# Attention in units of one head and 512 queries, with the second LayerNorm inside its last steps

## The edit

The attention loop goes over 64 units of one head and 512 queries, each of four steps. A step has four tiles of 128 keys against the same 512 queries for the exps, and still one tile of 128 queries for the maxima, now 7 tiles ahead and reduced in two halves of 1,024 keys. PV of one key tile is four matmuls of 128 queries each, every one in its own 32 columns of the array, 16 matmuls a step in place of four. The three parts of a unit's maxima are made on GpSimd and transposed on VectorE, and the sums of PV are transposed and inverted on VectorE and applied on GpSimd for each unit; TensorE's transposes for both are gone. Maxima and exps read the same operands. Before the loop the keys are projected and split ahead of the queries, and the first head's operands are copied inside SBUF. Statistics, scaling and transposes of the second LayerNorm for the first three blocks of 512 rows are put into the last seven steps, and the routing is done in two halves, the second among the experts of the second block.

```diff
-SHIFT_ROW = 96
-SCORE_ROWS = SHIFT_ROW
-LEAD = 3
-PRO = NT + LEAD
+SHIFT_ROW = ROWS
+ROWS_E = ROWS + SPLITS
+MINUS_ONES = float(np.array([0xBF80BF80], np.uint32).view(np.float32)[0])
+
+UNIT = 4
+UNITS = H * NB
+STEPS = H * NT
 PAIR = 2 * NT
-EB, MB, ACC, AUX = 0, 3, 6, 7
+PAIR_UNITS = 2 * NB
+PRO = 7
+PQ = PAIR * NB
+EB, MB, ACC = 0, 3, 7
 RING = 3
-WIDE = 6
-PRO_OFF = 2
-EARLY = 5
-FIRST_MAX = ([(m, 0) for m in range(EARLY)] + [(m, 2) for m in range(EARLY)] +
-             [(m, j) for m in range(EARLY, PRO) for j in (0, 2)])
-LONE = (2 * NT - PRO) * NB
-POOL_RESTS = 6
-ZT2 = 4
-DOWN = (4, 5, 7, 6)
-PSLOTS = 4
-MOPS = 4
+WIDE = 4
...
+            def first_keys(n):
+
+                col = slice(n * BANK, (n + 1) * BANK)
+                for r in range(SPLITS):
+                    dst = qk_k[r * BLOCK:(r + 1) * BLOCK, 0, col]
+                    sp.dma_start(dst, parts[0:HD, 1, :, col]).then_inc(keys0, 16)
...
+                for cc in range(TPB):
+                    sp.dma_start(rows[:, :, cc, :], mTs[32 * cc:32 * cc + SPLITS * TPB, e, :]).then_inc(shift[e], 16)
...
+            def split_max(unit, ul):
+
+                e = ul % 2
+                pool.wait_ge(max_ok, unit + 1)
+                if not isinstance(unit, int) or unit >= 2:
+                    pool.wait_ge(mT_ok, unit - 1)
+                nc.gpsimd.tensor_tensor(m_split[:, e, 0:UNIT], m_max[:, e, :], zeros[:], ALU.add).then_inc(m_chain, 1)
...
+            def add_context(unit, h, j, e):
+
+                pool.wait_ge(rs_ok, unit + 1)
+                sums = ctxT[:, e, :].rearrange("p (b d) -> p b d", d=32)
+                nc.gpsimd.tensor_tensor(ctx_n[:], sums[:, :, 0:HD], rs[:, e, :].unsqueeze(2).broadcast_to([P, TPB, HD]),
+                                        ALU.mult).then_inc(n_ok, 1)
+                pool.wait_ge(n_ok, unit + 1)
+                xs = x_sb[:, j * TPB:(j + 1) * TPB, head_columns(h)]
+                nc.gpsimd.tensor_tensor(xs, xs, ctx_n[:], ALU.add).then_inc(x1_ok, 1)
...
+            def reduce_half(tile, mu, half):
+
+                bank = MB + 2 * half
+                dve.wait_ge(m_full, NB * tile + 2 * half + 2)
+                nc.vector.tensor_reduce(m_part[:, mu // UNIT % 2, mu % UNIT, half:half + 1],
+                                        ps[:, bank:bank + 2, :].rearrange("p a n -> p (a n)"),
+                                        AX_X, ALU.max).then_inc(m_done, 1)
+
+            def combine_max(unit, ul):
+
+                e = ul % 2
+                dve.wait_ge(m_done, 2 * UNIT * (unit + 1))
+                nc.vector.tensor_tensor(m_max[:, e, :], m_part[:, e, :, 0], m_part[:, e, :, 1],
+                                        ALU.max).then_inc(max_ok, 1)
+
+            def transpose_max(unit, ul, visits):
+
+                e = ul % 2
+                dve.wait_ge(m_ready, unit + 1)
+                if visits is not None:
+                    dve.wait_ge(shift[e], SHIFT * visits)
+                nc.vector.transpose(mTs[:, e, :], m_split[:, e, :]).then_inc(mT_ok, 1)
+
+            def transpose_context(unit, e, used):
+
+                dve.wait_ge(pv_done, UNIT * (unit + 1))
+                if used:
+                    dve.wait_ge(x1_ok, unit - 1)
+                nc.vector.transpose(ctxT[:, e, :], ps[:, ACC, 0:P]).then_inc(ctxT_ok, 1)
...
+                    mu = k + PRO
+                    unit, ul = PAIR_UNITS * p + k // UNIT, k // UNIT
+                    before = k % UNIT == 1 and not (first and ul == 0)
+                    after = not last or ul + 1 < PAIR_UNITS
+                    do_max = not last or mu < PAIR
+                    if before:
+                        transpose_context(unit - 1, (ul + 1) % 2, not first or ul >= 3)
+                    if do_max:
+                        reduce_half(PAIR * p + mu, mu, 0)
+                    if before:
+                        invert_sums(unit - 1, (ul + 1) % 2)
+                    if do_max:
+                        reduce_half(PAIR * p + mu, mu, 1)
+                    if k % UNIT == 0 and after:
+                        combine_max(unit + 1, ul + 1)
+                    if k % UNIT == 1 and after:
+                        visits = NB * p + (ul + 1) // 2
+                        transpose_max(unit + 1, ul + 1, None if first and ul == 0 else visits)
+                    if last and k == 25:
+                        second_statistics(0)
+                    if last and k == 26:
+                        second_statistics(1)
+                    if last and k == 27:
+                        second_standard(0)
+                        second_standard(1)
+                    if last and k == 29:
+                        second_norm(0)
+                    if last and k == 30:
+                        second_norm(1)
+                        second_statistics(2)
+                    if last and k == 31:
+                        second_standard(2)
+                        route_logits(0)
+                        second_norm(2)
...
+            route_sigmoid(0)
+            transpose_context(UNITS - 1, 1, True)
+            invert_sums(UNITS - 1, 1)
+            route_zone(0)
+            second_statistics(3)
+            hidden(0)
+            second_standard(3)
+            hidden(1)
+            second_norm(3)
+            route_best(0, 6, 10)
+            hidden(2)
+            route_logits(1)
+            route_second(0)
             hidden(3)
+            route_weights(0)
...
+                if n == E:
+                    route_sigmoid(1)
+                if n == E + 1:
+                    route_zone(1)
+                if n == E + 2:
+                    route_best(1, 6, 10)
+                if n == E + 3:
+                    route_second(1)
+                if n == E + 4:
+                    route_weights(1)
...
-            def values(step, k):
-
-                b = (k // NT) % 2
-                kt = k % NT
-                pe.wait_ge(p_done, (step + 1) * NB)
-                for j in range(NB):
-                    last = mm(ps[32 * j:32 * j + 32, ACC, :], v_head[:, b, kt, :],
-                              probs[:, k % PSLOTS, j * BANK:(j + 1) * BANK], start=(kt == 0), stop=(kt == NT - 1))
-                last.then_inc(pv_done, 1)
...
+            for tile in range(PRO):
+                if tile == UNIT:
+                    pe.wait_ge(query0_rest, SPLITS * (NB - 1) * 16)
+                for i in range(NB):
+                    score(tile, tile, i)
...
+            def context(p, k, first=False):
+
+                b, g, step = k // NT % 2, k % UNIT, PAIR * p + k
+                if k % NT == 0:
+                    pe.wait_ge(vh_ok, 2 * p + b + 1)
+                if g == 0 and not (first and k == 0):
+                    pe.wait_ge(ctxT_ok, PAIR_UNITS * p + k // UNIT)
+                pe.wait_ge(p_done, NB * (step + 1))
+                for i in range(UNIT):
+                    kt = UNIT * g + i
+                    slot = probs[:, (NB * k + i) % PSLOTS, :].rearrange("p (b c q) -> p c b q", b=TPB, c=TPB)
+                    for cc in range(TPB):
+                        last = mm(ps[32 * cc:32 * cc + 32, ACC, 0:P].rearrange("p (b q) -> p b q", b=TPB),
+                                  v_head[:, b, kt, :], slot[:, cc], start=(kt == 0), stop=(kt == NT - 1))
+                last.then_inc(pv_done, 1)
...
+                        mm(ps[:, exp_bank(q, last), :], qk_k[0:ROWS_E, b, kt * P:(kt + 1) * P],
+                           qk_q[0:ROWS_E, b, j * BANK:(j + 1) * BANK], start=True, stop=True).then_inc(s_full, 1)
                         if do_max:
-                            score((m // NT) % 2, m % NT, j, q,
-                                  PRO * NB if first and q < RING else (p * PAIR + PRO) * NB + previous(q) + 1)
-                    if k == 0:
-                        if not first:
-                            values(p * PAIR - 1, PAIR - 1)
-                    else:
-                        if (k - 1) % NT == 0:
-                            pe.wait_ge(vh_ok, 2 * p + b + 1)
-                            if not first or b == 1:
-                                pe.wait_ge(cx_ok, 2 * p + b)
-                        values(p * PAIR + k - 1, k - 1)
-                    if k % NT == 2 and not (first and k == 2):
-                        sums_transpose(2 * p + b - 1)
+                            score(PAIR * p + mu, mu, i)
+                    if k > 0:
+                        context(p, k - 1, first)
+                    elif not first:
+                        context(p - 1, PAIR - 1)
+                    if last and k == 28:
+                        second_transpose(0)
+                    if last and k == 29:
+                        second_transpose(1)
+                    if last and k == 30:
+                        logits(0)
+                        logits(1)
+                    if last and k == 31:
+                        second_transpose(2)
...
```

(309 more changed lines are left out.)

708 lines of the change are left out of this document (293 added, 415 removed).

## The computation

```python
x = L0_attn_hidden_states                      # (1, 2048, 128)
h = _layernorm(x) * (1 + ca) + sa
# attention: H = 16 heads, HD = 8
q = h @ Wq + bq; k = h @ Wk + bk; v = h @ Wv + bv
q = q * cos_pos + _rotate_half_interleaved(q) * sin_pos
k = k * cos_pos + _rotate_half_interleaved(k) * sin_pos
scores = jnp.einsum('bhqd,bhkd->bhqk', q, k) / jnp.sqrt(HD)
probs = jax.nn.softmax(scores, axis=-1)
x = x + ga * jnp.einsum('bhqk,bhkd->bhqd', probs, v)
h = _layernorm(x) * (1 + cb) + sb
# feed-forward: E = 8 experts of 128, mixed by routing weights
weights = _routing_weights(h, Wr, temperature)
gate = jnp.einsum('btd,edi->beti', h, Wg)
up = jnp.einsum('btd,edi->beti', h, Wu)
e_out = jnp.einsum('beti,eid->betd', _silu(gate) * up, Wd)
x = x + gb * jnp.einsum('bte,betd->btd', weights, e_out)
```

## Where the time went without the edit

| | before |
|---|---|
| median of 3 runs | 932.7 us (932.36 to 932.99) |
| profiled execution, span | 932.9 us |
| TensorE busy | 890.1 us (95%) |
| weight loads busy (overlap) | 307.5 us (33%) |
| VectorE busy | 761.9 us (82%) |
| ScalarE busy | 584.6 us (63%) |
| GpSimd busy | 67.6 us (7%) |
| first reduction of maxima on the chain | 53.41 us |
| first PV starts | 103.46 us |
| last PV on the chain starts | 821.26 us |
| first matmul of the experts starts | 839.60 us |
| granted clock from 60 to 97 us / from 130 to 820 us | 0.50 / 1.00 |

### One profiled run, no edit

How to read it: one execution, slowest core, us unless ns; L and a number is a source line. 1 busy time by engine, 2 the same in 40 slices (tenths; PEclk the granted TensorE clock), 3 DMA queues, 4 the chain that set the end, 5 groups by cost and what they waited for, 6 DMA issues and landing times.

```text
span 932.9 us, 16668 instructions
## 1 busy us (share of the span) xinstructions
PE 890.1 (95%) x4712; PEld 307.5 (33%) x4712; DVE 761.9 (82%) x1433; ACT 584.6 (63%) x1139; POOL 67.6 (7%) x99
## 2 busy tenths in 40 slices
PE   6678999999999999999999999999999999969998
PEld 4311233233323233333333323233333332244665
DVE  4999888888888888888888888888888885038666
ACT  3400577777777777777777777777777778952221
POOL 4880000000000000000000000000000000020000
PEclk9955899999999999999999999999999999979999
DMA  5360201010202010102010101010101010000000
GB/s 166 125 155 1 52 1 52 1 52 2 52 1 51 0 51 1 51 1 51 1 51 5 46 5 46 7 44 8 43 13 38 1 26 2 1 1 0 12 12 24
DMA packets 19762, 29.15 MB, mean 31 GB/s; under 512 B 3782, under 2 KB 14664, under 8 KB 19472
## 3 DMA queue, kind: packets, MB, share of 16 engines
q1 hardware_dynamic: 18428, 25.90, 10.6%
q10 hardware_dynamic: 1300, 2.82, 0.9%
HBM read 24.32 MB, written 4.19 MB: 31 GB/s over the span
## 4 chain that ended last, share of the span: by engine, by line
PE 85%; DVE 6%; issue 5%; ACT 3%; DMA 0%; POOL 0%; DVEq 0%; ACTq 0%
PE ps L906 26%; PE ps L932 25%; PE ps L862 23%; PE ps L994 3%; ACT probs L488 3%; PE ps L984 2%; PE ps L985 2%; PE ps L875 1%; DVE m_part L683 1%; PE ps L975 1%; DVE probs L607 1%; DVE probs L610 1%; DVE probs L612 1%; DVE stats L551 0%; DMA x_sb<-_attn_hidden_states_dram 0%
## 5 line engine op out<-in xcount | busy, mean ns | idle before, releaser
L638 DVE TENSOR_REDUCE m_part<-ps 128x1 f32<-128x512 f32 x948 | 593.3, 683 | 82.5 <-PE ps L862 81.7
L488 ACT ACTIVATE probs<-ps 128x512 f32<-128x512 f32 x1024 | 529.4, 604 | 185.6 <-PE ps L932 185.4
L932 PE MATMUL ps<-e_q,e_k 128*128 128x512 bf16 x1024 | 383.1, 383 | 1.3 <-issue 1.3
L862 PE MATMUL ps<-m_k,m_q 96*128 96x512 bf16 x948 | 362.0, 382 | 0.5 <-DVE m_part L683 0.5
L906 PE MATMUL ps<-probs,v_head 128*32 128x512 f32 x2048 | 272.8, 605 | 0.7 <-ACT probs L488 0.6
L932 PEld LDWEIGHTS ps<-e_q,e_k 128*128 128x128 bf16 x1024 | 98.5, 98 | 294.0 <-ACT probs L488 205.5
L862 PEld LDWEIGHTS ps<-m_k,m_q 96*128 96x128 bf16 x948 | 92.5, 98 | 105.0 <-DVE m_part L638 47.1
L906 PEld LDWEIGHTS ps<-probs,v_head 128*32 128x32 f32 x2048 | 40.3, 108 | 93.4 <-ACT probs L488 87.6
L520 ACT ACTIVATE probs<-ps 128x512 f32<-128x512 f32 x32 | 19.1, 597 | 63.5 <-PE ps L985 63.5
L891 PE MATMUL ps<-m_k,m_q 96*128 96x512 bf16 x76 | 38.9, 621 | 15.9 <-DMA m_k<-qk_split_scratch 9.8
L375 POOL COPY v_head<-v_sb 128x128 f32 (+1 forms) x16 | 4.6, 290 | 562.4 <-PE ps L906 562.3
(11 more groups left out here) (128 smaller groups left out, 301.1 us busy)
## 6 DMA issues: line engine op xcount, KB each, us to landing
m_q<-qk_split_scratch SPq DMA_DIRECT2D x48, 96.0 KB
e_q<-qk_split_scratch SPq DMA_DIRECT2D x48, 96.0 KB
e_k<-qk_split_scratch SPq DMA_DIRECT2D x48, 96.0 KB
m_k<-qk_split_scratch SPq DMA_DIRECT2D x45, 96.0 KB
qk_split_scratch<-parts SPq DMA_DIRECT2D x8, 384.0 KB, 2.8
x_sb<-_attn_hidden_states_dram SPq DMA_DIRECT2D x4, 256.0 KB, 5.0
probs<-in_cos_dram ACTq DMA_DIRECT2D x1, 1024.0 KB, 6.6
probs<-in_sin_dram ACTq DMA_DIRECT2D x1, 1024.0 KB, 8.5
```

The source lines that it names most:

```text
L488: nc.scalar.activation(probs[:, k % PSLOTS, j * BANK:(j + 1) * BANK], ps[:, exp_bank(q, last), :], ACT.Exp, scale=SCALE).then_inc(p_done, 1)
L638: nc.vector.tensor_reduce(m_part[:, b, k % NT, j:j + 1], ps[:, MB + (before + j) % RING, :], AX_X, ALU.max).then_inc(m_done, 1)
L862: mm(ps[:, MB + n % RING, :], m_q[0:SCORE_ROWS, b, k * P:(k + 1) * P], m_k[0:SCORE_ROWS, b, j * BANK:(j + 1) * BANK], start=True, stop=Tru ...
L932: mm(ps[:, exp_bank(q, last), :], e_k[:, b, (k % NT) * P:(k % NT + 1) * P], e_q[:, b, j * BANK:(j + 1) * BANK], start=True, stop=True).the ...
```

## Timing with the edit

Slower: a run takes 1.4% more time than it did.

The kernel after takes 946.1 us (945.04 to 946.58, 4 runs) against 932.5 us before, a ratio of 1.0138 with a 95% interval of 1.0123 to 1.0152: 13.6 us slower.

A forecast was written before the change was run, and what follows sets the result against it. TensorE was taken to bound the attention loop, VectorE's reductions the stretch before it and ScalarE the last 19 steps; savings less added costs came to 50 us, giving 883, plus 12 for starts: 895 us, range 868 to 965.

The forecast's parts named there:

- what PV in small matmuls costs: Attention loop, PV in 128-query matmuls: stays near 1 us a step with perfect overlap in four column groups, plus 12 us for starts.
- the 32 records: PV on TensorE: 32 matmul records per step for 8, with the same columns, at 27 to 31 ns a record.
- their starts: Starts of the small PV matmuls in the attention loop: 0.05 us per step allowed, 12 us in all.
- the strongest way to a slower kernel: Small PV matmuls or loads overlap badly: 50 ns a record, PV 1.6 us, near 1,030 us; slower was given 0.29.
- 94 ns a record for the logits: Logits, bound by loads of 128 columns, take 94 ns a record, so a 32-column load some 24 ns.
- Maxima 7 tiles ahead in place of 19: Before the loop: 12 of 19 tiles reduced ahead leave, 29 us, and about 7 us more ahead of them.
- 29 us by reductions left out: VectorE before the loop: 24 double reductions of 1.22 us leave, 29 us saved.
- 7 us by an earlier start: Ahead of the first reductions: about 7 us saved, as keys go straight from SBUF and the gate chain shrinks.
- 10 us back for twelve more steps with maxima: Attention loop: twelve more steps carry maxima at 2.83 instead of 1.97 us, 10 us lost.
- 12 us for TensorE's transposes: Attention loop: TensorE's transposes of sums and shifts go, about 0.05 us per step, 12 us saved in all.
- The tail: Last exp to first expert matmul, 18 us: second LayerNorm of 12 tiles moves into the last steps, perhaps 12 us won.

## Looking back

### Why the prediction was wrong

**The main cause.** TensorE's loop body grew from 394 matmuls to 768, because PV is made of 16 matmuls a step in place of four, and at each jump back its code had to be loaded again. That is more than all of the slowdown. Each of the five jumps back left TensorE idle for 3.8 us, behind which the granted clock was 0.50 in place of 1.00 for one or two steps. A pair of heads took 99.3 us on average where 32 steps of 2.86 are 91.5, and the five jumps together lost 37.7 us. With only TensorE's loop written out as straight code the kernel took 909.2 us in place of 946.1, and is then faster than before (a ratio of 0.973). With only the PV matmuls cut in four in the kernel before, it took 962.5 us in place of 932.5 and had the same five idle pieces. Writing out the loop of the kernel before changed nothing (932.5 us).

The Trainium skill states the mechanism in "Runtime: NRT & Kernel Launch", Instruction fetch mechanics: instructions are loaded ahead in order, and a taken branch to a place outside the current window of two pages makes the engine wait for a DMA. On the wait the runs agree: from 200 to 700 us the instruction queue moved 66 packets with the jumps and TensorE idled, 55 packets as straight code and it never idled, and 4 with the small body. On the size they agree with neither of its figures. By the same section of the Trainium skill TensorE holds 128 KiB, or 2,048 instructions, and the window is two pages of 256. As an estimate from the records (a bf16 matmul leaves one record and one weight load, an fp32 one two of each) a body with PV in pieces of 256 queries has 266 x 2 + 256 x 4, about 1,560 instructions, fewer than the 2,048; the run took 956.9 us and had five idle pieces of 2.7 to 3.9 us. The body before has about 1,040, more than the 512 of two pages, and was not loaded again (4 packets in 500 us). The measurement decides: about 1,040 stay, and about 1,560 don't.

**The step that failed: what PV in small matmuls costs.** The prediction priced the 32 records by their time in the array, allowed 0.05 us a step for their starts, and named slow records as the strongest way to a slower kernel. In the array they cost even less: PV took 1.01 us against 0.99, and a step 2.86 us where 2.83 had been read and 2.85 is the measured spacing before, so the starts came to some 4 us and not 12. Their cost as code was left out altogether; it was not in the sum, in the range or in the case for a slower kernel. The missing term is 37 us by the two medians (946.1 less 909.2). One term behind the price was read without its clock: the prediction takes 94 ns a record for the logits and scales the load of 32 columns from it, but the row has 1.51 us for 8 records, 189 ns each, at a granted clock of 0.50. At a clock of 1.00 the logits of the kernel after, with its loop written out, take 101 ns a record (8 in 0.81 us), so the price was little off.

**Maxima 7 tiles ahead in place of 19: right in direction, 7 us too large.** The first PV was to come 36 us sooner, 29 us by reductions left out and 7 us by an earlier start. It came 27 us sooner (76.11 for 103.46 us; 29 us, 74.28, with the loop written out, whose work up to there is the same). The 7 us of the earlier start did not come: the first reduction was at 52.93 us for 53.41 (51.10 with the loop written out). Keys first and copies inside SBUF don't help while the first score waits for the last of the eight projections and for the values. The chain of the kernel after:

```profile
48.31 0.63 ACT parts L511
...
50.81 0.98 ACT v_sb L504 x2
...
51.88 1.02 PE ps L984 x2
...
52.93 9.43 DVE m_part L676 x8
```

The 29 us came nearly in full, but as the net of three parts. From the first reduction to the end of the last one on the chain 12.0 us pass in place of 44.3, 32.3 us less: ten reductions stand there in place of 38, and the last four of the 14 run beside what follows. The transposed maxima then have to travel, 4.1 us more than before, and the first step takes 7.0 us for 5.8, since the clock was still 0.50. This is the chain there:

```profile
62.54 2.27 DVE m_part L676 x2
64.81 0.13 DVE mTs L693
...
64.95 0.84 SPq L293
...
65.85 0.74 SPq L293
...
66.63 0.70 SPq L293
...
67.37 1.69 DMA qk_q<-mTs
...
69.10 0.61 PE ps L1052
```

The four small transfers of a unit's maxima, each 0.7 to 0.8 us to issue, stand between the last of these reductions and the first step: 4.2 us, once.

**The steps: right in the net, by terms that made up for each other.** The prediction gave 10 us back for twelve more steps with maxima, won 12 us for TensorE's transposes and allowed 12 us for starts, a net of +10. From the first to the last PV the kernel before needed 717.8 us, the one with the loop written out 728.6 us (74.28 to 802.89), which is +10.8. By the spacing of PV on the two chains (estimates), twelve more steps with maxima cost some 10.5 us and the starts 4 in place of 12. The transposes had taken 9 and not 12. Not foreseen were 4 us behind the first PV, where the clock is still 0.50 (the next two start 5.39 and 4.15 us on, for 2.86), and 2.5 us for the last steps, which now carry the second LayerNorm. The agreement of the sum is luck.

**The tail: 12 us foreseen, 8 won.** From the last PV to the end, 111.6 us before became 103.2 us in the kernel with the loop written out. The first matmul of the experts starts 1.0 us behind the last PV, for 18.3 us before, so 17.3 us were won at that place. Behind it 8.9 us were lost again. TensorE waits 7.8 us among the experts for their products on VectorE (2.6 before) and 0.5 us for the last LayerNorm, and the last logits and transposes now stand there too. The last block's LayerNorm stands behind the routing of the first half on VectorE and waits for GpSimd once more. The chain of the kernel after:

```profile
844.09 2.00 issue
846.08 1.06 POOLq L69
...
847.14 0.03 issue
847.17 1.13 DVE z_sb L603 x4
```

The parts close: -29.2 ahead of the first PV, +10.8 up to the last and -8.4 behind it are -26.8 us, and the profiled executions are 906.1 and 932.9 us. The jumps add the 37.1 us up to 943.2.

### What to carry to other kernels

When a change cuts matmuls into more, smaller ones inside a hardware loop, count the instructions of the loop body on that engine as well as the time of each matmul: a body that is loaded again pays at every jump back (3.8 us idle here), and TensorE may pay again through its clock (another 3 to 5 us in the kernel after). The sign in a profile is an idle piece put down to "issue" at the period of the loop, together with more packets on the queue that loads its instructions. Writing the loop out is the test; straight code of the same instructions was loaded without any wait. A smaller body is the other way: the one of 394 matmuls never waited.

### What was not expected of the hardware

Cutting fp32 matmuls of 512 columns into four of 128, with 32-column weights in four column groups, was free in the array: 8 records in 0.99 us, 16 in 1.00 and 32 in 1.01, though the weight loads' busy time rose from 307.5 to 476.7 us.

Idle pieces of nearly the same length had different consequences. In the kernel before with PV in pieces of 128 queries, the clock fell behind 3.02, 3.61 and 3.24 us of idle time but not behind 3.39 and 3.14. With pieces of 256 queries it fell behind 2.79, 3.28, 3.86 and 2.73 us but not behind 2.75. All five of the kernel after (3.75 to 3.96 us) were followed by the half clock. So from 2.73 to 3.39 us the length of the idle piece doesn't decide it alone; what does stays open.
